# Expert weights loaded piece by piece under the last query tile of attention

## The chip, the cores and the metric

The kernel runs on one core of a Trainium2 chip. The metric is device time in microseconds of one execution. Three runs of the kernel before took 543.79 to 545.84 us, median 545.56. The profile is of one further execution, which took 544.66 us.

## The reference

The input is one sequence of 1024 tokens of width 256, in 32-bit floats. Four blocks follow one another, each added to what it got: `x = x + f(layernorm(x))`.

1. A state-space mixer (input projection, causal convolution, chunked scan with two heads of 128) followed by a gated feed-forward net of width 1024.
2. A product with the mean-scaled sum of eight 256 x 256 factors, plus a bias.
3. Causal attention whose 32 query heads share 8 key and value heads of width 64. Since a group of four query heads is summed over before the product with the keys, it is attention with 8 heads.
4. A mixture of 8 experts. A router takes the softmax over eight logits and keeps the two best experts of each token; each expert computes `silu(x w1) * (x w3)` of width 704 and multiplies it by `w2`; the two results are added with the router's weights.

```
g = einsum('th,eih->tei', x, w1);  u = einsum('th,eih->tei', x, w3)
a = silu(g) * u
y = einsum('tei,ehi->teh', a, w2);  out = einsum('te,teh->th', combine, y)
```

## The kernel before, in words

Tokens lie in 8 tiles of 128 (TT = 8). Every engine has its own instruction list, and the lists meet in semaphores: `wait_ge(s, n)` holds an engine until semaphore s has reached n. The engine SP issues nearly all DMAs, in the order in which they are written, and they share one hardware queue. GpSimd (POOL) issues the indirect ones on a queue of its own.

**Attention** goes over 32 steps m (STEPS), four pairs of heads for each query tile i. In step m TensorE writes the scores of a pair (`scores`, L1690 and L1696), VectorE takes the row maxima (L1247), ScalarE the exponentials (L795), TensorE transposes them (L1711), ScalarE and VectorE copy them out of PSUM (L803, L1253), and two steps later TensorE multiplies them with the values (`attended`, L1726). Queries are split into a high and a low part, `q_hi` and `q_lo`, by GpSimd (`split_queries`, L579 and L581), one query tile ahead. When all eight sums of a query tile are known, VectorE takes the reciprocals and spreads them over columns, `inv_cols` (L1261), TensorE transposes these (L1738), and ScalarE copies the result to `inv_rows` (L809). VectorE multiplies the attended values by them (`zT`, L1269, and for the last tile in two parts L1277), TensorE applies the output projection (L1747), and VectorE adds the result to the residual x (L1282).

**Routing** follows tile by tile, mixed into the attention steps of the next tiles: normalisation, logits (L1762), choice, counts (L1771, L1772), slots (L1327 to L1333, L1314 to L1319). GpSimd scatters the normalised rows of a tile to the slots of their two experts in the DRAM tensor `expert_in` (L606, two scatters for a tile). When all 16 scatters have landed (L449) SP loads the first two slot tiles (L446).

**The expert loop** goes over 23 slot tiles. For each, TensorE transposes the loaded rows (L1812), ScalarE and VectorE split the transposed rows (L876, L1391), and TensorE computes gate and up projection (L1824) and the down projection (L1844). The weights w1 and w3 of the tile's expert are also split, by ScalarE into a high part (`weights_hi`, L869) and by VectorE into a low one (`weights_lo`, L1405), both an iteration ahead. Before the first expert's weights are split, ScalarE waits for the table of experts (`s_eid`), all 16 loads of w1 and w3 (`s_e13`), all nine stores to the output (`s_out`) and the last logits. TensorE waits for the same 16 loads, then runs 40 dummy matmuls (`keep_busy`, L1464), waits for the table, runs 24 more and waits for the first slot tile.

**Memory.** Two large tensors in SBUF are used over and over. `early`, 22528 columns, in the end holds w1 of the 8 experts (columns 0 to 11263) and w3 (11264 to 22527), 1408 columns for an expert of either. In attention its columns 17408 to 18431 hold `inv_rows` and `inv_cols`, and 18432 to 22527 the high part of the keys, 1024 columns for a pair of heads. So w3 of experts 0 to 3 can be loaded while attention runs, experts 4 and 5 cover the reciprocals (and 5 a little of the keys of the first two pairs), 6 and 7 lie on keys alone. `mid`, 12288 columns, in the end holds the down weights `ew2`, 1536 columns for an expert. In attention its columns 0 to 4095 hold the queries before their split, 4096 to 8191 the low part of the keys, and 8192 to 12287 the values. Of the 1536 columns of an expert 1280 come in one load for each expert, and the last 256, for 64 partitions only, in one load for all experts (L441, called the tail below).

**SP's order around the change** (L411 to L441): after the last projection the 8 loads of w1 and the first 4 of w3, then a store for each finished output tile up to tile 6, each waiting for its tile (`s_x3`), then w3 of experts 6 and 7 and the down weights of 0 and 1 when the scores that read the memory under them are done (`s_sc`), then w3 of 4 and 5 when the last tile's `zT` is done (`s_zT`), then the last output tile, then the remaining six down weights and the tail when the last attended product is done (`s_pv`).

Of the kernel before, what the change touches and what calls it, by code (L numbers as in the profile page):

```python
# [28 lines left out]
ALU = mybir.AluOpType  # L29
# [3 lines left out]
P = 128  # L33
T = 1024
TT = T // P
D = 256
KD = D // P
# [11 lines left out]
HEADS = 8  # L49
# [3 lines left out]
QB = QKV // P  # L53
E = 8
I = 704
IH = I // 2
IB = (I + P - 1) // P
ILAST = I - (IB - 1) * P
# [15 lines left out]
def build(nc, x_in, small_in, const_in, w_in, w_out, f_w13, f_w2, factors, ffn_bias, wq, wk, wv, wo,  # L74
          gate, m_w1, m_w3, m_w2, m_w2t, out):
    slots_in = nc.dram_tensor("expert_in", [SLOT_TILES * P, SLOT_W], F32, kind="Internal").ap()
    with ExitStack() as ctx:
# [59 lines left out]
        qkv_src = [early[:, c:c + KD * QKV] for c in (WQ_AT, kv_at, kv_at + KD * QKV)]  # L137
        inv_rows = early[:, R_AT:R_AT + QB * P]
        inv_cols = early[:, R_AT + QB * P:K_AT]
        ew1 = view(early, 0, E, KD * I)  # L140
        ew3 = view(early, E * KD * I, E, KD * I)

# [185 lines left out]
        PAIRS = HEADS // 2  # L328
# [12 lines left out]
        def score_banks(u):  # L341
            m, h = divmod(u, 2)
            return 2 * h if m // PAIRS >= GT else 2 * (m % 2) + h

        def inv_bank(i):
            return 6 + (i + 1) % 2 if i < TT - 1 else 0

# [37 lines left out]
        def _(sp):  # L385
# [27 lines left out]
            sp.wait_ge(s_qd, vector_fills(FILLS - 1))  # L413
            early_w3 = (R_AT - E * KD * I) // (KD * I)
            below_k = -(-(K_AT - E * KD * I) // (KD * I))
            for e in range(E):
                sp.dma_start(ew1[:, e], m_w1[:, e]).then_inc(s_e13, 16)
            for e in range(early_w3):
                sp.dma_start(ew3[:, e], m_w3[:, e]).then_inc(s_e13, 16)

            sp.dma_start(out[T:, :], pad[:, 0:D]).then_inc(s_out, 16)
            for t in range(TT - 1):
                sp.wait_ge(s_x3, t + 1)
                sp.dma_start(out[t * P:(t + 1) * P, :], x[:, t, :]).then_inc(s_out, 16)

            for e in range(below_k, E):
                pairs_over = -(-(E * KD * I + (e + 1) * KD * I - K_AT) // T)
                sp.wait_ge(s_sc, (TT - 1) * HEADS + 2 * min(pairs_over, PAIRS))
                sp.dma_start(ew3[:, e], m_w3[:, e]).then_inc(s_e13, 16)
            sp.wait_ge(s_sc, TT * HEADS)  # L430
            for e in range(2):
                sp.dma_start(ew2[:, e, 0:(IB - 1) * D], m_w2[:, e]).then_inc(s_e2, 16)
            sp.wait_ge(s_zT, TT + 1)
            for e in range(early_w3, below_k):
                sp.dma_start(ew3[:, e], m_w3[:, e]).then_inc(s_e13, 16)
            sp.wait_ge(s_x3, TT)
            sp.dma_start(out[(TT - 1) * P:T, :], x[:, TT - 1, :]).then_inc(s_out, 16)
            sp.wait_ge(s_pv, TT * HEADS // 2)
            for e in range(2, E):
                sp.dma_start(ew2[:, e, 0:(IB - 1) * D], m_w2[:, e]).then_inc(s_e2, 16)  # L440
            sp.dma_start(mid[0:ILAST, :].rearrange("p (e r) -> p e r", e=E)[:, :, (IB - 1) * D:],  # L441
                         m_w2t).then_inc(s_e2, 16)

            def load_slots(i, b):
                tile = nc.sync.value_load(region[0:1, bass.ds(i, 1)], min_val=0, max_val=SLOT_TILES - 1)
# [193 lines left out]
        def _(act):  # L639
# [165 lines left out]
            def reciprocal_rows(i):  # L805
                act.wait_ge(s_inv_tr, i + 1)
                if i >= 1:
                    act.wait_ge(s_zT, i)
                nc.scalar.copy(inv_rows, ps[:, inv_bank(i), :]).then_inc(s_inv, 1)  # L809

            def routed_feature_major(i):
                act.wait_ge(s_rT, i + 1)
# [110 lines left out]
        def _(dve):  # L923
# [331 lines left out]
            def reciprocals(i):  # L1255
                dve.wait_ge(s_pr, (i + 1) * HEADS)
                c = slice(i * HEADS, (i + 1) * HEADS)
                if i >= 1:
                    dve.wait_ge(s_inv_tr, i)
                link(V.reciprocal(pinv[:, c], psums[:, c]))  # L1260
                V.tensor_copy(inv_cols.rearrange("p (n d) -> p n d", n=HEADS),  # L1261
                              pinv[:, c].unsqueeze(2).broadcast_to([P, HEADS, DH])).then_inc(s_pinv, 1)

            def attended_normalised(i):
                dve.wait_ge(s_inv, i + 1)
                dve.wait_ge(s_pv, (i + 1) * PAIRS)
                if i >= 1:
                    dve.wait_ge(s_ao, i)
                V.tensor_tensor(zT.rearrange("p a b -> p (a b)"), ps[:, 6 + i % 2, :], inv_rows,  # L1269
                                ALU.mult).then_inc(s_zT, 1)  # L1270

            def last_normalised():
                dve.wait_ge(s_inv, TT)
                dve.wait_ge(s_ao, TT - 1)
                for c, m in ((slice(0, (QB - 1) * P), STEPS - 2), (slice((QB - 1) * P, QB * P), STEPS - 1)):
                    dve.wait_ge(s_pv, m + 1)
                    V.tensor_tensor(zT.rearrange("p a b -> p (a b)")[:, c], ps[:, attended_bank(m), c],  # L1277
                                    inv_rows[:, c], ALU.mult).then_inc(s_zT, 1)

            def add_attention(i):  # L1280
                dve.wait_ge(s_ao, i + 1)
# [176 lines left out]
        def _(pe):  # L1458
# [272 lines left out]
            def reciprocals_transposed(i):  # L1731
                pe.wait_ge(s_pinv, i + 1)
                if i == TT - 1:
                    pe.wait_ge(s_pr, TT * HEADS)
                elif i >= 1:
                    pe.wait_ge(s_cnt_read, i)
                for pair in range(PAIRS):
                    last = nc.tensor.transpose(ps[:, inv_bank(i), pair * P:(pair + 1) * P],  # L1738
                                               inv_cols[:, pair * P:(pair + 1) * P], ident)
                last.then_inc(s_inv_tr, 1)  # L1740

            def attention_out(i):
# [211 lines left out]
```

## Time and profile before

| what | value |
|---|---|
| runs | 543.79, 545.56, 545.84 us |
| profiled execution | 544.66 us |
| its span, first to last instruction | 542.8 us |
| TensorE matmul busy | 507.2 us, 93% of the span |
| TensorE weight load busy | 417.1 us, 77% |
| VectorE busy | 350.3 us, 65% |
| ScalarE busy | 277.8 us, 51% |
| GpSimd busy | 182.8 us, 34% |
| mean granted TensorE clock | 0.98 of full speed |
| moved by DMA | 47.47 MB, 87 GB/s over the span |

Busy time counts instructions that compute; issue of DMAs, waits and register work are not in it. Matmuls are pipelined, and their ends are modelled, so a busy TensorE isn't TensorE at its peak. Times in all views are microseconds from the start of the span. The releaser of a wait is inferred from semaphore events. The granted clock is a share of 2.4 GHz: 1.00 is 2.4 and 0.50 is 1.2 GHz, and a mean in between is a stretch that has both.

### The profile page before, as it was taken

The numbers are of one execution on the slowest core, as the hardware profiler recorded it, in microseconds if no ns is written. First come the engines' busy times: TensorE is split into PE (matmuls) and PEld (weight loads), VectorE is DVE, ScalarE is ACT, GpSimd is POOL, SyncE is SP. The second block draws the span as 40 slices with busy tenths as digits, with TensorE's granted clock in tenths as the row PEclk, the third lists the DMA queues.
The fourth block names the chain that finished last, engine by engine and source line by source line (L and its number), as shares of the span: only waits on it lengthen the run. The fifth ranks groups of instructions, "written<-read, shape, count | busy, mean of one in ns | idle before, by whom it ended". The sixth has DMA issues, their size and how long they took to land.

```text
span 542.8 us, 10008 instructions
## 1 busy us (share of the span) xinstructions
PE 507.2 (93%) x3307; PEld 417.1 (77%) x3308; DVE 350.3 (65%) x859; ACT 277.8 (51%) x520; POOL 182.8 (34%) x235
## 2 busy tenths in 40 slices
PE   8989989989989998989999999748999999999994
PEld 5648968978968866767778888637888888888883
DVE  5976879448447346656767676716677777777760
ACT  2594544235123356655657554306666667766651
POOL 3028549973022033332332110300333333333332
PEclk9999999999999999999999999869999999999998
DMA  8999020000010079000000006950222122222211
GB/s 324 402 339 317 3 79 0 1 1 0 2 40 0 1 277 381 32 31 21 11 32 21 12 21 221 361 146 21 41 40 30 30 37 39 39 39 39 29 18 22
DMA packets 25813, 47.47 MB, mean 87 GB/s; under 512 B 2224, under 2 KB 21168, under 8 KB 25392
## 3 DMA queue, kind: packets, MB, share of 16 engines
q1 hardware_dynamic: 21408, 41.76, 22.0%
q0 software_dynamic: 4080, 5.15, 6.4%
q8 instruction: 22, 0.36, 0.3%
q10 hardware_dynamic: 288, 0.08, 0.1%
q14 instruction: 15, 0.12, 0.1%
HBM read 32.01 MB, written 14.98 MB: 87 GB/s over the span
## 4 chain that ended last, share of the span: by engine, by line
PE 83%; ACT 5%; DVE 5%; DMA 3%; issue 2%; POOL 1%; POOLq 0%; SPq 0%; ACTq 0%; DVEq 0%
PE ps L1824 16%; PE ps L1844 11%; PE ps L1606 8%; PE ps L1711 6%; PE ps L1696 6%; PE ps L1726 6%; PE ps L1669 4%; PE ps L1635 4%; PE ps L1747 3%; PE ps L1832 3%; PE ps L1501 3%; PE ps L1673 2%; PE ps L1690 1%; PE ps L1588 1%; DMA work<-expert_in 1%
## 5 line engine op out<-in xcount | busy, mean ns | idle before, releaser
L1824 PE MATMUL ps<-split,xsT 128*128 128x512 f32 (+1 forms) x414 | 95.6, 385 | 1.0 <-DVE split L1405 1.0
L1824 PEld LDWEIGHTS ps<-split,xsT 128*128 128x128 f32 x414 | 76.4, 192 | 13.5 <-issue 1.2
L1405 DVE TENSOR_TENSOR split<-early,split 128x1408 fp32r<-128x1408 f32 x46 | 72.7, 1622 | 6.2 <-ACT split L869 5.8
L625 POOL TENSOR_TENSOR rstd<-mhalf 128x1 f32<-128x1 f32 x23 | 21.7, 943 | 129.7 <-ACT work L865 129.7
L1844 PE MATMUL ps<-mid,work 128*128 x276 | 63.4, 379 | 0.8 <-ACT work L858 0.8
L869 ACT CAST split<-early 128x1408 fp32r x46 | 62.6, 1365 | 0.8 <-issue 0.8
L1247 DVE TENSOR_REDUCE nmax<-ps 128x1 f32<-128x128 f32 (+7 forms) x64 | 45.5, 752 | 21.2 <-PE ps L1696 20.9
L1844 PEld LDWEIGHTS ps<-mid,work 128*128 128x128 f32 x276 | 52.0, 190 | 7.0 <-issue 1.0
L1387 DVE TENSOR_TENSOR work<-work,ps 128x704 f32<-128x704 f32 x23 | 20.4, 888 | 44.9 <-PE ps L1824 44.9
L854 ACT ACTIVATE work<-ps 128x704 f32<-128x704 f32 x22 | 16.8, 762 | 48.4 <-PE ps L1824 48.4
L626 POOL DMA_INDIRECT out<-work,slot_i x23 | 35.8, 1557 | 4.1 <-issue 1.7
L795 ACT ACTIVATE work<-ps,nmax 128x128 f32<-128x128 f32 (+7 forms) x48 | 35.9, 752 | 1.9 <-DVE nmax L1247 1.9
L803 ACT COPY work<-ps 128x512 f32<-128x512 f32 (+3 forms) x32 | 16.2, 506 | 34.1 <-PE ps L1711 33.3
L1711 PE MATMUL ps<-cst,work 128*128 128x128 f32 x216 | 31.5, 278 | 0.8 <-ACT rows L803 0.3
L1711 PEld LDWEIGHTS ps<-cst,work 128*128 128x128 f32 x216 | 24.2, 141 | 6.2 <-ACT work L795 4.0
L767 ACT ACTIVATE work<-ps 128x512 f32<-128x512 f32 x16 | 9.6, 598 | 36.0 <-PE ps L1606 36.0
L606 POOL DMA_INDIRECT expert_in<-rows,slot_i x16 | 16.2, 1014 | 30.7 <-DVE rows L1319 27.9
L586 POOL TENSOR_TENSOR rstd<-veps,mhalf 128x1 f32<-128x1 f32 x8 | 4.5, 564 | 60.2 <-DVE veps L1291 60.2
L579 POOL CAST q_hi<-mid 128x128 fp32r<-128x128 f32 x32 | 9.9, 310 | 41.0 <-PE ps L1696 40.5
L1464 PE MATMUL ps<-neg_s,ident_b 128*128 128x256 bf16 x135 | 20.3, 313 | 3.5 <-DMA early<-m_w 2.2
L1501 PE MATMUL ps<-rows,early 128*128 128x512 f32 x48 | 21.7, 599 | 0.6 <-ACT rows L655 0.6
L1726 PE MATMUL ps<-work,mid 128*64 128x128 f32 x288 | 19.3, 278 | 2.8 <-ACT early L809 2.7
(255 smaller groups left out, 1128.7 us busy)
## 6 DMA issues: line engine op xcount, KB each, us to landing
early<-m_w SPq DMA_DIRECT2D x16, 704.0 KB, 8.7
expert_in<-pad SPq DMA_DIRECT2D x8, 1040.0 KB, 12.2
mid<-m_w SPq DMA_DIRECT2D x8, 640.0 KB, 9.4
work<-expert_in SPq DMA_DIRECT2D x23, 130.0 KB, 2.9
early<-factors SPq DMA_DIRECT2D x1, 2048.0 KB, 11.6
early<-wq SPq DMA_DIRECT2D x1, 2048.0 KB, 15.8
mid<-f_w SPq DMA_DIRECT2D x1, 2048.0 KB, 20.5
rows<-x_in SPq DMA_DIRECT2D x4, 256.0 KB, 3.7
```

Of the source, the lines that this page charges most:

```text
L626: nc.gpsimd.indirect_dma_start(out=out, out_offset=bass.IndirectOffsetOnAxis(ap=dest_now[:, b:b + 1], axis=0), in_=ey[:, b], in_offset=Non ...
L795: nc.scalar.activation(probs[u % 4][:, 0:w], score_row(u), ACT.Exp, bias=nmax[:, u:u + 1], accum_out=psums[:, u:u + 1]).then_inc(s_pr, 1)
L869: nc.scalar.copy(split_w[0][:, :, w * I:(w + 1) * I], expert_w(e, w)).then_inc(s_whi[w], 1)
L1247: V.tensor_reduce(nmax[:, u:u + 1], score_row(u), AX_X, ALU.max, negate=True).then_inc(s_max, 1)
L1405: V.tensor_tensor(lo, expert_w(e, w), hi.bitcast(F32), ALU.subtract).then_inc(s_wlo[w], 1)
L1501: last = mm(ps[:, 2 + q % 4, :], win_sb[:, k, fb * P:(fb + 1) * P], hT[:, k, g * GW:(g + 1) * GW], start=(k == 0), stop=(k == KD - 1))
L1606: last = mm(ps[:, 2 + 2 * w + q % 2, :], fw13_split[pw][:, w * KD + k, f * P:(f + 1) * P], hT_split[ph][:, k, g * GW:(g + 1) * GW], start= ...
L1696: last = mm(ps[:, banks[h] + a, 0:w], q[half, pair, :], k[half, pair, a * 512:a * 512 + w], start=(part == 0 and a < diag), stop=(part == ...
L1711: last = nc.tensor.transpose(ps[:, pT_banks(u) + j // 4, (j % 4) * P:(j % 4 + 1) * P], probs[u % 4][:, j * P:(j + 1) * P], ident)
L1726: last = mm(ps[h * DH:(h + 1) * DH, attended_bank(m), pair * P:(pair + 1) * P], v_sb[:, j, n * DH:(n + 1) * DH], pT[(2 * m + h) % 4][:, j ...
L1824: last = mm(up_flat[:, c0:c1], xsT[px][b][:, k, :], split_w[pw][:, k, c0:c1], start=(k == 0 and px == pw), stop=(k == KD - 1 and px == 1))
L1844: last = mm(ps[:, 6, 0:D], eaT[:, b, c, :], we[:, c, :], start=(c == 0), stop=(c == IB - 1))
```

## The change

SP's order is rewritten from the point where the finished output tiles are stored. Tiles 0 to 5 are stored as before. Then the down weights and the remaining w3 weights are issued in pieces, each behind a wait for what lies under it: the down weights of experts 0 and 1 when all queries are split (`s_qs`), those of 2, 3 and 4 and w3 of 4 to 7 when the last query tile's scores of the pairs of keys under them are done, w3 of 4 and 5 also when `zT` of tile 6 is done. Output tile 6 is stored next, then come the down weights of experts 5 to 7 and the tail behind the last attended product, and last the store of output tile 7.

So that w3 of experts 4 and 5 can go before the last tile's reciprocals are used, these get another place: `inv_rows` and `inv_cols` of tile 7 lie in `work`, columns 5120 to 6143, where the split queries were. The four places that write or read them take the place from two new functions.

```diff
--- before.py
+++ after.py
@@ -137,6 +137,7 @@
         qkv_src = [early[:, c:c + KD * QKV] for c in (WQ_AT, kv_at, kv_at + KD * QKV)]
         inv_rows = early[:, R_AT:R_AT + QB * P]
         inv_cols = early[:, R_AT + QB * P:K_AT]
+        inv_last = slice(5120, 5120 + QB * P), slice(5120 + QB * P, 5120 + 2 * QB * P)
         ew1 = view(early, 0, E, KD * I)
         ew3 = view(early, E * KD * I, E, KD * I)
 
@@ -342,6 +343,12 @@
             m, h = divmod(u, 2)
             return 2 * h if m // PAIRS >= GT else 2 * (m % 2) + h
 
+        def inv_rows_of(i):
+            return inv_rows if i < TT - 1 else work[:, inv_last[0]]
+
+        def inv_cols_of(i):
+            return inv_cols if i < TT - 1 else work[:, inv_last[1]]
+
         def inv_bank(i):
             return 6 + (i + 1) % 2 if i < TT - 1 else 0
 
@@ -413,33 +420,45 @@
             sp.wait_ge(s_qd, vector_fills(FILLS - 1))
             early_w3 = (R_AT - E * KD * I) // (KD * I)
             below_k = -(-(K_AT - E * KD * I) // (KD * I))
+            assert (below_k * KD * I + E * KD * I) <= K_AT + (PAIRS - 1) * T
+            below_k_lo = QB * T // (IB * D)
+            below_v = 2 * QB * T // (IB * D)
             for e in range(E):
                 sp.dma_start(ew1[:, e], m_w1[:, e]).then_inc(s_e13, 16)
             for e in range(early_w3):
                 sp.dma_start(ew3[:, e], m_w3[:, e]).then_inc(s_e13, 16)
 
             sp.dma_start(out[T:, :], pad[:, 0:D]).then_inc(s_out, 16)
-            for t in range(TT - 1):
+            for t in range(TT - 2):
                 sp.wait_ge(s_x3, t + 1)
                 sp.dma_start(out[t * P:(t + 1) * P, :], x[:, t, :]).then_inc(s_out, 16)
 
+            def down_weights(e):
+                sp.dma_start(ew2[:, e, 0:(IB - 1) * D], m_w2[:, e]).then_inc(s_e2, 16)
+
+            sp.wait_ge(s_qs, STEPS)
+            for e in range(below_k_lo):
+                down_weights(e)
+            for pair in range(PAIRS):
+                sp.wait_ge(s_sc, (TT - 1) * HEADS + 2 * (pair + 1))
+                for e in range(below_k_lo, below_v):
+                    if -(-((e + 1) * IB * D - QB * T) // T) == pair + 1:
+                        down_weights(e)
+                if pair == PAIRS - 2:
+                    sp.wait_ge(s_zT, TT - 1)
+                    for e in range(early_w3, below_k):
+                        sp.dma_start(ew3[:, e], m_w3[:, e]).then_inc(s_e13, 16)
             for e in range(below_k, E):
-                pairs_over = -(-(E * KD * I + (e + 1) * KD * I - K_AT) // T)
-                sp.wait_ge(s_sc, (TT - 1) * HEADS + 2 * min(pairs_over, PAIRS))
                 sp.dma_start(ew3[:, e], m_w3[:, e]).then_inc(s_e13, 16)
-            sp.wait_ge(s_sc, TT * HEADS)
-            for e in range(2):
-                sp.dma_start(ew2[:, e, 0:(IB - 1) * D], m_w2[:, e]).then_inc(s_e2, 16)
-            sp.wait_ge(s_zT, TT + 1)
-            for e in range(early_w3, below_k):
-                sp.dma_start(ew3[:, e], m_w3[:, e]).then_inc(s_e13, 16)
+            sp.wait_ge(s_x3, TT - 1)
+            sp.dma_start(out[(TT - 2) * P:(TT - 1) * P, :], x[:, TT - 2, :]).then_inc(s_out, 16)
+            sp.wait_ge(s_pv, TT * HEADS // 2)
+            for e in range(below_v, E):
+                down_weights(e)
+            sp.dma_start(mid[0:ILAST, :].rearrange("p (e r) -> p e r", e=E)[:, :, (IB - 1) * D:],
+                         m_w2t).then_inc(s_e2, 16)
             sp.wait_ge(s_x3, TT)
             sp.dma_start(out[(TT - 1) * P:T, :], x[:, TT - 1, :]).then_inc(s_out, 16)
-            sp.wait_ge(s_pv, TT * HEADS // 2)
-            for e in range(2, E):
-                sp.dma_start(ew2[:, e, 0:(IB - 1) * D], m_w2[:, e]).then_inc(s_e2, 16)
-            sp.dma_start(mid[0:ILAST, :].rearrange("p (e r) -> p e r", e=E)[:, :, (IB - 1) * D:],
-                         m_w2t).then_inc(s_e2, 16)
 
             def load_slots(i, b):
                 tile = nc.sync.value_load(region[0:1, bass.ds(i, 1)], min_val=0, max_val=SLOT_TILES - 1)
@@ -806,7 +825,7 @@
                 act.wait_ge(s_inv_tr, i + 1)
                 if i >= 1:
                     act.wait_ge(s_zT, i)
-                nc.scalar.copy(inv_rows, ps[:, inv_bank(i), :]).then_inc(s_inv, 1)
+                nc.scalar.copy(inv_rows_of(i), ps[:, inv_bank(i), :]).then_inc(s_inv, 1)
 
             def routed_feature_major(i):
                 act.wait_ge(s_rT, i + 1)
@@ -1258,7 +1277,7 @@
                 if i >= 1:
                     dve.wait_ge(s_inv_tr, i)
                 link(V.reciprocal(pinv[:, c], psums[:, c]))
-                V.tensor_copy(inv_cols.rearrange("p (n d) -> p n d", n=HEADS),
+                V.tensor_copy(inv_cols_of(i).rearrange("p (n d) -> p n d", n=HEADS),
                               pinv[:, c].unsqueeze(2).broadcast_to([P, HEADS, DH])).then_inc(s_pinv, 1)
 
             def attended_normalised(i):
@@ -1266,7 +1285,7 @@
                 dve.wait_ge(s_pv, (i + 1) * PAIRS)
                 if i >= 1:
                     dve.wait_ge(s_ao, i)
-                V.tensor_tensor(zT.rearrange("p a b -> p (a b)"), ps[:, 6 + i % 2, :], inv_rows,
+                V.tensor_tensor(zT.rearrange("p a b -> p (a b)"), ps[:, 6 + i % 2, :], inv_rows_of(i),
                                 ALU.mult).then_inc(s_zT, 1)
 
             def last_normalised():
@@ -1275,7 +1294,7 @@
                 for c, m in ((slice(0, (QB - 1) * P), STEPS - 2), (slice((QB - 1) * P, QB * P), STEPS - 1)):
                     dve.wait_ge(s_pv, m + 1)
                     V.tensor_tensor(zT.rearrange("p a b -> p (a b)")[:, c], ps[:, attended_bank(m), c],
-                                    inv_rows[:, c], ALU.mult).then_inc(s_zT, 1)
+                                    inv_rows_of(TT - 1)[:, c], ALU.mult).then_inc(s_zT, 1)
 
             def add_attention(i):
                 dve.wait_ge(s_ao, i + 1)
@@ -1736,7 +1755,7 @@
                     pe.wait_ge(s_cnt_read, i)
                 for pair in range(PAIRS):
                     last = nc.tensor.transpose(ps[:, inv_bank(i), pair * P:(pair + 1) * P],
-                                               inv_cols[:, pair * P:(pair + 1) * P], ident)
+                                               inv_cols_of(i)[:, pair * P:(pair + 1) * P], ident)
                 last.then_inc(s_inv_tr, 1)
 
             def attention_out(i):
```

## Rows read from the trace of the kernel before

**Rows 1.** Windows: busy per engine (instructions), then TensorE clock, DMA share, GB/s.
```profile
345.00:350.00 5.00, 4.07 (x25) 3.06 (x26) 3.21 (x15) 1.33 (x2) 1.92 (x2) 0.71 1.00 399
350.00:355.00 5.00, 4.75 (x41) 3.89 (x39) 3.16 (x2) 1.49 (x2) 0.00 (x0) 0.95 1.02 422
355.00:360.00 5.00, 0.00 (x0) 0.00 (x0) 0.00 (x0) 0.00 (x0) 0.00 (x0) 0.73 1.01 181
360.00:365.00 5.00, 2.98 (x9) 2.19 (x10) 1.70 (x8) 0.75 (x2) 0.00 (x0) 0.50 0.03 7
```

**Rows 2.** The chain that ended last, 340 to 420 us: start, us, what.
```profile
346.72 6.40 DMA expert_in<-rows,slot_i
...
354.16 6.89 DMA work<-expert_in
...
361.10 0.70 PE ps L1812 x2
...
362.23 0.43 DVE xsT L1391
...
362.71 0.69 PE ps L1812 x2
363.39 4.78 PE ps L1824 x12
...
379.74 3.82 PE ps L1824 x18
```

**Rows 3.** SP's timeline, 270 to 362 us: start, us, what.
```profile
337.93 1.39 SPq L435 DMA_DIRECT2D early<-m_w  x2
340.42 0.34 SPq L437 DMA_DIRECT2D out<-rows  x1
340.81 3.63 SPq L440 DMA_DIRECT2D mid<-m_w  x6
344.48 0.67 SPq L441 DMA_DIRECT2D mid<-m_w2t  x1
```

**Rows 4.** DMA issues around 342-347, 338, 317-320, 364-420 us, then all of early.
```profile
mid<-m_w2t SPq DMA_DIRECT2D x1, 512.0 KB, 16.3
expert_in<-rows,slot_i POOLq DMA_INDIRECT x4, 6.5
...
early<-m_w SPq DMA_DIRECT2D x1, 704.0 KB, 4.0
...
expert_in<-rows,slot_i POOLq DMA_INDIRECT x2, 2.5
...
work<-expert_in SPq DMA_DIRECT2D x9, 130.0 KB, 2.8
...
DMA to landing us min/median/max: 4.0/8.7/19.3
```

**Rows 5.** Timelines of GpSimd and TensorE (two rows), 296 to 375 us.
```profile
306.26 0.46 POOL L581 TENSOR_TENSOR q_lo<-mid,q_hi 128x128 fp32r<-128x128 f32 x1
...
324.46 0.62 PE L1696 MATMUL ps<-k_lo,q_hi 64*128 64x512 f32 x4
...
335.60 1.97 PE L1726 MATMUL ps<-rows,mid 128*64 128x128 f32 x32
```

**Rows 6.** Timelines of ScalarE and VectorE, 296 to 373 us.
```profile
348.00 0.19 ACT L896 COPY veps<-mhalf 128x1 f32<-128x1 f32 x1 [3.24 <-DVE eid L1378]
...
350.37 3.16 DVE L1405 TENSOR_TENSOR split<-early,split 128x1408 fp32r<-128x1408 f32 x2 [1.76 <-ACT split L869]
```

**Rows 7.** TensorE's timeline, 300 to 375 us; in brackets idle before and releaser.
```profile
343.36 0.37 PE L1772 MATMUL ps<-rt,cst 128*128 128x8 f32 x2
345.93 8.83 PE L1464 MATMUL ps<-neg_s,ident_b 128*128 128x256 bf16 x64 [2.20 <-DMA early<-m_w]
```

**Rows 8.** Groups by line and shape, 300-329 and 329-355 us: count, busy, mean ns.
```profile
L1711 PE MATMUL ps<-cst,work 128*128 128x128 f32 x54 | 7.3, 277 | 0.1
...
L1711 PE MATMUL ps<-cst,work 128*128 128x128 f32 x8 | 1.1, 280 | 0.0
```

## Prediction

> **What bounds the kernel now.** I read the share of busy time per engine first: TensorE is busy in 93% of the span and leads the chain of work that ended last, so only a stretch in which TensorE stands still can give back much. The windows show one such stretch, between attention and the expert loop: from 355 to 360 us no engine computes at all, while the DMA engines are fully busy [rows 1]. Then I followed the chain through it [rows 2]. The last scatter of the routed rows lands 6.40 us after its start, the load of the first expert tile, which may start only then, takes 6.89 us, and two transposes with a ScalarE and a VectorE copy between them lead to the first expert matmul at 363.39. SP's timeline says what fills the DMA engines meanwhile: from 337.93 on it issues experts 4 and 5 of the w3 weights, the last output tile, six down-weight loads and the down-weight tail, last of all at 344.48 [rows 3]. The tail lands 16.3 us later, at 360.8, and the tile load, behind it on the same queue, at 361.05. Both waits of the chain are short when nothing else moves: tile 5's scatters, into idle queues, land in 2.5 us, tile loads inside the expert loop in 2.8 [rows 4]. So 4 us in the scatter and 4 us in the tile load are other transfers' time.
>
> **What moves.** The waits that the new order puts ahead of each piece are met at these times, none of which the change touches: the last query is split at 306.72, the last score is done at 325.08, the last attended product at 337.57 [rows 5]. Scores of the last query tile's first three pairs lie between the first two. So down weights of experts 0 and 1 go at about 307, those of 2 and 3 and the w3 weights of 4 and 5 pair by pair behind them, and down expert 4 with w3 experts 6 and 7 at 325.1. By the 422 GB/s of a full queue [rows 1] a down load of 0.655 MB (640 KB in the rows) takes 1.55 us and a w3 load of 0.721 MB 1.7: these nine loads need 5 x 1.55 + 4 x 1.7 = 14.6 us of transfer in the 30 us from 307 to 337.6. All can land before the last attended product. Moved past SP's queue are only output tiles 6 and 7; nobody but the final count of stores waits for them.
>
> After 337.57 there remain three down loads and the tail. One load into an idle queue lands 4.0 us after issue [rows 4]: 337.65 + 4.0 = 341.65, two more at 1.55 make 344.8. The tail of 0.524 MB goes slower: the 355 to 360 window, mostly the tail, ran at 181 GB/s [rows 1], so 0.524 MB takes 2.9 us at least; with half a microsecond of mixed end I take 3.4, landing at 348.2 (bounds 347 to 349.5). That is 12.6 us before the 360.8 of now.
>
> The last output tile is ready at the same 340.4 as now [rows 3], but now stands behind the tail. The tile load behind the tail landed 0.3 us after it; a store I allow up to 2: 348.5 to 351.5, taken 349.2. This is a new wait, because ScalarE counts all nine stores before it splits the first expert's weights. Now ScalarE begins at 348.00 with the table of experts, and VectorE ends the second half at 350.37 + 3.16 = 353.53 [rows 6]. So the halves end 5.53 us after ScalarE starts: 349.2 + 5.53 = 354.7. Queued behind them on VectorE is the copy of the first tile's transpose, 0.43, then 0.7 us of transpose to the first expert matmul [rows 2], with small gaps: store landing + 6.7, that is 355.9. If the store landed by 348.00, it would cost nothing.
>
> **The scatter and the tile load.** The last scatter still starts at 346.72: VectorE's routing chain and GpSimd before it have no DMA in them that the change moves. Alone it would land at 349.2; as slow as now, at 353.2 [rows 4]. By then only the tail (until 348.2) shares the engines, so I stay near the clean row and take 350.2. The Trainium skill's page "DMA: Bandwidth & Descriptors", section "Queues, rings and completion order", says that each DMA engine takes turns between its queues packet by packet. By that rule a scatter pays little for a full queue beside it, and would land at about 349.2 here; the trace of now disagrees, since the four scatters beside full queues took 6.5 us and not 2.5. SP needs 1.04 us from scatter to issue (353.12 to 354.16), the load 2.8: it lands at 350.2 + 1.04 + 2.8 = 354.0 (353.1 to 357.1), against 361.05. From landing to first expert matmul it is 2.34 us now [rows 2], 2.0 if the transposes run at the full clock: 356.0 (355.1 to 359.4). Both paths, by store and by tile load, end at 356.0, and the first expert matmul moves from 363.39 by 7.4 us. Bounds by rows: 4.0 (scatter as slow as now) to 8.3.
>
> **The clock.** Now 12 matmuls take 4.78 us there [rows 2], in a stretch with the granted clock at 0.50, the lower level of 1.2 GHz, after TensorE had stood still from 354.8 to 361.1 [rows 1]. In the loop 18 take 3.82; by columns (12 x 512 of 8448) the 12 are 2.8 at 2.4 GHz. So 0 to 2.0 us more can come back. The 64 dummy matmuls ahead start at 345.93 now, after 2.2 us of waiting for the w3 loads, and end at 354.76 [rows 7]; with the weights there they follow the routing at once, from 343.73. Of the 8.83 us that they take now part runs at the lower clock; I reckon 7.3 us, which ends them near 351, as the table of experts that the last 24 also wait for is there by ScalarE's start at 348.00 [rows 6]. TensorE then idles about 3 us, transposes, waits once more: shorter than now, but 2.2 us of waiting at 343.7 was already followed by a fall to 0.5 in the next stretch (345 to 350 has mean 0.71) [rows 1]. I take 0.7 of the 2.0.
>
> **Costs at nothing.** Reciprocals of the last tile go to the place of the split queries: same two operations, same shapes, one ScalarE and one VectorE copy; the wait that makes them safe (all exponentials) is there already. Cost 0; the rows know no price by place. What hides the early loads is attention, whose engines don't wait for them. If loads slowed it, it would show where loads already run beside it: from 329 to 355, with full queues, the 128x128 transposes of L1711 took 280 ns, against 277 in 300 to 329 [rows 8], 1%. On the 31 us from 307 to 338 that bounds the loss at 0.3 us; I take 0. After 372 us the expert loop is bound by TensorE and moves as a whole.
>
> **Sum.** 7.4 + 0.7 = 8.1 us. The profiled execution took 544.66 us with a span of 542.8 (1.9 lies around it): 536.6. The median of the runs is 0.9 higher, at 545.56, with runs from 543.79; I place the forecast between the two references, at 536.9.
>
> **Rivals.**
> - The tail holds nothing: scatter clean, store in time, and TensorE stays at 2.4 GHz. Gain 8.3 + 2.0 = 10.3, 534.4. For it: the tail is done by 348. Against: the scatter at 346.72 overlaps it, and the store comes after it. That rule of the Trainium skill (same page and section) would make the scatter clean. Chance 0.17.
> - The scatter stays slow, at 6.5 us, because it is queued while loads and tail still drain. First matmul at 359.4, clock low as now: gain 4.0, 540.7. For it: all four scatters of now, both tiles', were slow and the tile 6 scatters, at 342.2, still meet full loads. Against: the engines are empty for the last 2 to 3 us of it. Chance 0.15.
> - Slower: the last store, now behind down weights and tail, becomes the bound through ScalarE's count of stores. Each microsecond past 348 then moves the first expert matmul by one, at landing + 6.7; above 356.7 the kernel is slower than now. At 19.3 us to landing, the longest of a weight load behind others [rows 4], it lands at 359.7 and the matmul starts at 366.4: 3.0 lost, 547.7. Against: that load stood behind eleven others, this store behind four, of which the first has landed soon after it is issued. Chance 0.04.
> - The change doesn't do what it says: SP is held at one of its new waits, in the order of its queue, and the early pieces go no earlier than now. Then the time stays at 545.3. Against: SP's new waits are all met in the order in which they stand (306.7, 325.1, 337.6). Chance 0.05.
>
> **How the numbers follow.** The forecast, a gain of 6 to 9.5 us (535.2 to 539.5 with the two references), has 0.59. The range takes in the clean and the slow-scatter rival, and half a microsecond of run spread at each end: 533.6 to 541.3. About 0.5% (2.7 us) is what a measurement can tell here; the first three cases (0.59 + 0.17 + 0.15) are all faster by more, 0.91 less 0.01 for a slow scatter with a late store; same 0.06, slower 0.04.
>
> **What would show it.** Right: no idle wait of TensorE for the w3 weights at 343.7; the nine loads issued from 307 on, the last four transfers from 337.6; the tail landing near 348; the last scatter in 2.5 to 4 us; tile loads in under 3 us; first expert matmul near 356, and 12 matmuls in under 4.8 us. ScalarE's first cast of expert weights later than 348.9 shows the store's new wait. Wrong would be: scatter at 6 us, casts starting past 352, or slower transposes and scores between 307 and 338.

## The result, and the profile after

The changed kernel takes 536.34 us (median of 4 runs, 535.38 to 536.91) against 544.67 us (4 runs) of the kernel before: 8.3 us or 1.5% less from median to median. The ratio estimated from the runs is 0.9862, 95% interval 0.983 to 0.9893, that is 5.8 to 9.3 us less. The forecast was 536.9, with a range from 533.6 to 541.3. The profiled execution took 535.96 us, its span 534.1 (before 544.66 and 542.8).

In what follows, "before" is the kernel before and "after" the changed kernel. Lines of the compute engines stand 19 lower in the file of after: L1843 of after is L1824 of before, L888 is L869, L1424 is L1405, L1831 is L1812. The kernels below have shifts of their own, between none and 22.

SP's timeline of after (start, us, line, issue); it answers to [rows 3]:

```profile
306.79 6.61 SPq L437 DMA_DIRECT2D mid<-m_w  x4
322.57 0.80 SPq L450 DMA_DIRECT2D early<-m_w  x2
325.19 0.33 SPq L437 DMA_DIRECT2D mid<-m_w  x1
325.56 0.92 SPq L452 DMA_DIRECT2D early<-m_w  x2
329.01 0.34 SPq L454 DMA_DIRECT2D out<-rows  x1
337.66 1.28 SPq L437 DMA_DIRECT2D mid<-m_w  x3
338.98 0.67 SPq L458 DMA_DIRECT2D mid<-m_w2t  x1
340.47 0.36 SPq L461 DMA_DIRECT2D out<-rows  x1
```

Nine loads are now issued beneath attention, from 306.79 to 326.5. Four of them, w3 of experts 6 and 7 and the down weights of 0 and 1, already were, though later, as SP's timeline of before shows:

```profile
329.34 0.92 SPq L429 DMA_DIRECT2D early<-m_w  x2
330.31 1.21 SPq L432 DMA_DIRECT2D mid<-m_w  x2
```

The other five, 3.4 MB, are new there, and only three down loads, the tail and the last store follow the last attended product. How long those took is in the DMA issues of after, 337 to 348 us (KB each, us from issue to landing; [rows 4] for before), with the first tile loads from 347 to 356 us as the last line:

```profile
mid<-m_w2t SPq DMA_DIRECT2D x1, 512.0 KB, 8.5
out<-rows SPq DMA_DIRECT2D x1, 128.0 KB, 7.2
expert_in<-rows,slot_i POOLq DMA_INDIRECT x4, 4.4
...
work<-expert_in SPq DMA_DIRECT2D x3, 130.0 KB, 2.1
```

The tail is there at 338.98 + 8.5 = 347.5, 13.3 us earlier than before. The chain that ended last, which answers to [rows 2] (start, us, what):

```profile
346.77 3.21 DMA expert_in<-rows,slot_i
...
351.02 2.14 DMA work<-expert_in
...
353.21 0.46 PE ps L1831 x2
...
354.10 0.44 DVE xsT L1410
...
354.57 0.69 PE ps L1831 x2
355.26 3.87 PE ps L1843 x12
...
363.08 4.13 PE ps L1843 x18
```

The scatter starts where it did, 0.05 us later, and takes 3.21 us for 6.40; the tile load takes 2.14 for 6.89. The first expert matmul starts at 355.26 for 363.39, 8.1 us earlier, and the 12 matmuls take 3.87 for 4.78.

ScalarE's and VectorE's timelines of after, for [rows 6], and TensorE's, for [rows 7] (in brackets the idle time before and who ended it):

```profile
348.04 0.19 ACT L915 COPY veps<-mhalf 128x1 f32<-128x1 f32 x1 [3.23 <-DVE eid L1397]
...
350.60 3.16 DVE L1424 TENSOR_TENSOR split<-early,split 128x1408 fp32r<-128x1408 f32 x2 [1.94 <-ACT split L888]
...
335.65 1.97 PE L1745 MATMUL ps<-rows,mid 128*64 128x128 f32 x32
343.63 4.53 PE L1483 MATMUL ps<-neg_s,ident_b 128*128 128x256 bf16 x40
348.58 2.79 PE L1483 MATMUL ps<-neg_s,ident_b 128*128 128x256 bf16 x24 [0.42 <-DVE region L1401]
353.21 0.44 PE L1831 MATMUL ps<-cst,work 128*128 128x128 f32 x2 [1.84 <-DMA work<-expert_in]
```

ScalarE still starts with the table of experts, so the last store, landed at 340.47 + 7.2 = 347.7, didn't hold it. The last attended product starts at 335.65 for 335.60 [rows 5]: that the 3.4 MB more beneath attention cost anything is not to be seen, since three executions of the changed kernel differ by 0.2 us at this place (table below). TensorE no longer waits for the w3 loads at 343.7.

The granted clock, in windows of after with the columns of [rows 1]:

```profile
345.00:347.00 2.00, 2.00 (x20) 1.79 (x19) 1.76 (x9) 0.00 (x0) 1.19 (x2) 1.00 1.12 233
...
352.00:353.00 1.00, 0.00 (x0) 0.00 (x0) 1.00 (x2) 0.00 (x0) 0.00 (x0) 1.00 0.52 133
...
355.00:356.00 1.00, 1.00 (x5) 0.81 (x4) 0.29 (x1) 0.37 (x1) 0.00 (x0) 0.50 0.06 16
...
358.00:359.00 1.00, 1.00 (x6) 0.80 (x6) 0.00 (x0) 0.00 (x0) 0.00 (x0) 1.00 0.45 121
```

The clock still falls to 0.50, the level of 1.2 GHz, after TensorE's 1.84 us of waiting for the tile and nearly a microsecond for the split of its transpose, but is back at 2.4 GHz before the 12 matmuls end.

### The profile page after: what moved, and what is told of

It reads as the page before. It is cut to its first block, busy times and chain, and to the rows that moved or that the text cites. A ratio compares the mean times of both kernels' runs of the same rounds, so it can differ in the third digit from the quotient of the medians.

```text
span 534.1 us, 10009 instructions
## 1 busy us (share of the span) xinstructions
PE 504.5 (94%) x3307; PEld 415.5 (78%) x3308; DVE 350.4 (66%) x859; ACT 277.8 (52%) x520; POOL 182.8 (34%) x235
## 4 chain that ended last, share of the span: by engine, by line
PE 84%; ACT 5%; DVE 5%; issue 2%; DMA 2%; POOL 1%; POOLq 0%; SPq 0%; ACTq 0%; DVEq 0%
PE ps L1843 16%; PE ps L1863 11%; PE ps L1625 8%; PE ps L1730 6%; PE ps L1715 6%; PE ps L1745 6%; PE ps L1688 4%; PE ps L1654 4%; PE ps L1766 3%; PE ps L1851 3%; PE ps L1520 3%; PE ps L1692 2%; PE ps L1709 1%; PE ps L1607 1%; PE ps L1831 1%
## 5 line engine op out<-in xcount | busy, mean ns | idle before, releaser
L1843 PE MATMUL ps<-split,xsT 128*128 128x512 f32 (+1 forms) x414 | 94.7, 382 | 1.0 <-DVE split L1424 1.0
L1843 PEld LDWEIGHTS ps<-split,xsT 128*128 128x128 f32 x414 | 75.8, 190 | 13.2 <-issue 1.2
L1424 DVE TENSOR_TENSOR split<-early,split 128x1408 fp32r<-128x1408 f32 x46 | 72.7, 1622 | 6.4 <-ACT split L888 6.0
L888 ACT CAST split<-early 128x1408 fp32r x46 | 62.7, 1365 | 1.0 <-issue 1.0
L822 ACT COPY rows<-ps 128x512 f32<-128x512 f32 (+3 forms) x32 | 16.3, 508 | 10.7 <-PE ps L1730 10.2
```

The source lines that it names most:

```text
L822: nc.scalar.copy(pT[u % 4][:, 0:w], ps[:, pT_banks(u), 0:w]).then_inc(s_pT, 1)
L888: nc.scalar.copy(split_w[0][:, :, w * I:(w + 1) * I], expert_w(e, w)).then_inc(s_whi[w], 1)
L1424: V.tensor_tensor(lo, expert_w(e, w), hi.bitcast(F32), ALU.subtract).then_inc(s_wlo[w], 1)
L1843: last = mm(up_flat[:, c0:c1], xsT[px][b][:, k, :], split_w[pw][:, k, c0:c1], start=(k == 0 and px == pw), stop=(k == KD - 1 and px == 1))
```

## Experiments

Runs of one kernel scatter by 1.5 to 6.6 us here; a microsecond that is lost or won in one stage is read more surely from the stage. The table gives, for each kernel, the start of the last attended products (32 matmuls on the chain), the start of the second expert's 18 matmuls, the difference, and the ratio of its runs to those of the kernel before that were taken beside them. It ends at the second expert's matmuls because there the first tile's clock and splits have had their effect; what follows took 170.7 to 171.1 us in the profiles of before, after, and the two best kernels below.

| kernel | attended | second expert | stage, us | ratio, 95% interval |
|---|---|---|---|---|
| before | 335.67 | 372.12 | 36.45 | 1 |
| after | 335.72 | 363.08 | 27.36 | 0.9862 (0.983 to 0.9893) |
| after, again | 335.95 | 363.12 | 27.17 | 0.9836 (0.9784 to 0.9889) |
| after, third time | 335.82 | 362.99 | 27.17 | 0.9851 (0.982 to 0.9883) |
| new place only | 335.87 | 373.07 | 37.20 | 1.0015 (0.9988 to 1.0042) |
| new order without the place | 334.22 | 365.46 | 31.24 | 0.9946 (0.9926 to 0.9967) |
| before, tile loads on ScalarE's queue | 335.72 | 372.53 | 36.81 | 1.0009 (0.9984 to 1.0035) |
| before, more dummies | 336.97 | 370.88 | 33.91 | 0.9962 (0.9942 to 0.9982) |
| after, store first | 335.81 | 365.98 | 30.17 | 0.9899 (0.9847 to 0.9952) |
| after, more dummies | 335.92 | 361.87 | 25.95 | 0.984 (0.9795 to 0.9886) |
| after, tail in two | 335.54 | 362.60 | 27.06 | 0.986 (0.9807 to 0.9913) |
| after, tail in two and more dummies | 334.29 | 359.89 | 25.60 | 0.9816 (0.9786 to 0.9845) |

### The new place alone

The four places of the reciprocals as in the change, SP's order as before.

> The kernel before with the last tile's reciprocals in the place of the split queries, and SP's order as it was. Theory A (the gain of the change comes from the order of the transfers alone; the place costs nothing): within 0.5 us of the kernel before, last attended product at 337.6, first expert matmul at 363.4. Theory B (the new place itself saves or costs time): the last tile's reciprocal copies or the product with them differ by over 0.1 us, and the time moves by more than 1 us.

The ratio is 1.0015 (0.9988 to 1.0042): no difference that these runs can tell from nothing, though the medians, 544.03 and 542.91, lie further apart than theory A allows. The profile decides about the place: the last tile's two copies took 0.43 and 0.59 us and the two parts of the product 0.56 and 0.29, at the old place and at the new. The first expert matmul came at 364.37 and not at 363.4, behind a tile load of 7.89 us instead of 6.89, which goes to other columns of `work`. So the place costs and gives nothing by itself. Its use is that it lets w3 of experts 4 and 5 go early, which the next kernel prices.

### The new order without the place

```diff
-                if pair == PAIRS - 2:
-                    sp.wait_ge(s_zT, TT - 1)
-                    for e in range(early_w3, below_k):
-                        sp.dma_start(ew3[:, e], m_w3[:, e]).then_inc(s_e13, 16)
...
+            sp.wait_ge(s_zT, TT + 1)
+            for e in range(early_w3, below_k):
+                sp.dma_start(ew3[:, e], m_w3[:, e]).then_inc(s_e13, 16)
             sp.wait_ge(s_pv, TT * HEADS // 2)
```

> The changed kernel without the new place: reciprocals stay where they were, so w3 of experts 4 and 5 go only behind the last tile's zT, ahead of the last three down loads, the tail and the last store. That leaves 1.44 MB more for the end of attention. Theory A (the end is set by when SP's queue has drained: tail, then last store, then ScalarE's casts): 1.44 MB at 420 GB/s is 3.4 us, tail at 350.9 instead of 347.5, store at 351.1, ScalarE's first cast 3 us later than its 349.1, first expert matmul 351.1 + 6.7 = 357.8, so 2.5 us slower than the changed kernel and 5.5 us faster than before. Theory B (only the scatter matters, and it is clean whenever the early loads are gone): scatter in 3.2 us as in the changed kernel, same time as the changed kernel, 8 us faster than before.

It gains, but far less: 0.9946, and a stage of 31.24 us, 4 us more than after and 5 less than before. Rows of its DMA issues (335 to 345 us), ScalarE's timeline and its chain:

```profile
out<-rows SPq DMA_DIRECT2D x1, 128.0 KB, 10.8
...
350.89 0.19 ACT L914 COPY veps<-mhalf 128x1 f32<-128x1 f32 x1 [7.57 <-DMA out<-rows]
...
357.51 4.00 PE ps L1842 x12
```

Here the rival's mechanism of the prediction is at work in full view: ScalarE waits 7.57 us for the store that stands behind 3.9 MB, and starts 0.16 us after the store landed at 339.92 + 10.81 = 350.73. The prediction's price, store landing plus 6.7, gives 357.43; measured is 357.51. Counted from the start of the span theory A's times (351.1 and 357.8) are met within 0.4 us, but attention ended 1.5 us earlier in this execution: from there each came about 1.2 us later than expected, and the loss to after is 4 us and not 2.5. What made the queue that much longer the run doesn't show. Theory B falls with its premise: the last scatter was not clean but took 6.0 us. Even so the transposes of the first tile began at 354.38, ahead of VectorE's split, which the store had delayed.

### Tile loads on a queue of their own, kernel before

```diff
-            for b in range(2):
-                load_slots(b, b)
...
+            act.wait_ge(s_scat, TOP * TT * 16)
+            for b in range(2):
+                tile = nc.scalar.value_load(region[0:1, bass.ds(b, 1)], min_val=0, max_val=SLOT_TILES - 1)
+                act.dma_start(xs[:, b], slots_in[bass.ts(tile, P), :]).then_inc(s_xs[b], 16)
```

> The kernel before, with only the first two slot tile loads issued by ScalarE, on a queue of its own, behind its casts of the first expert's weights. All other transfers as before, so tail and scatter as before (360.8 and 353.1). Theory A (the load took 6.9 us because it stands behind the tail in one queue): it lands 2.5 to 3.5 us after its issue at about 354, near 357, first expert matmul near 359.5, 4 us faster than before. Theory B (it is slow because the 16 DMA engines are shared, whatever the queue): lands near 361, time as before within 1 us.

Nothing came of it: 1.0009. The chain of this kernel, and its DMA issues from 345 to 366 us:

```profile
354.45 7.23 DMA work<-expert_in
...
mid<-m_w2t SPq DMA_DIRECT2D x1, 512.0 KB, 16.9
work<-expert_in ACTq DMA_DIRECT2D x2, 130.0 KB, 6.9
```

The tail, issued at 344.59, landed at 361.5, and the tile, on another queue, at 361.68. So my theory A falls: the load was not slow because it stood behind the tail in a queue. What it shares with the tail on either queue is the DMA engines, whose share of busy time was 1.01 from 355 to 360 us in before [rows 1]; whether the engines themselves held it or something behind them, this run can't tell. The Trainium skill's page "DMA: Bandwidth & Descriptors", section "Issuing engines are not separate DMA queues", says that DMAs from the scalar, sync and gpsimd engines run on the same 16 DMA engines and interleave, and that issuing from several saves only issue time; this run agrees, with 7.23 us against 6.89.

### The last store first, changed kernel

```diff
+            sp.wait_ge(s_x3, TT)
+            sp.dma_start(out[(TT - 1) * P:T, :], x[:, TT - 1, :]).then_inc(s_out, 16)
             sp.wait_ge(s_pv, TT * HEADS // 2)
...
-            sp.wait_ge(s_x3, TT)
-            sp.dma_start(out[(TT - 1) * P:T, :], x[:, TT - 1, :]).then_inc(s_out, 16)
```

> The changed kernel with the last output tile stored ahead of the last three down loads and the tail, as in the kernel before, so these go 3 us later (340.8 instead of 337.7) and the tail lands near 350.7. ScalarE can't be held by the store then. Theory A (transfers in flight slow the scatter and the tile load on whatever queue they are): scatter lands at 351.5 to 353.2, the tile at 355 to 357, first expert matmul 2 to 4 us later than in the changed kernel. Theory B (a queue is slowed only by what stands in it): scatter as in the changed kernel, in 3.2 us, the tile load issued at 351.0 lands at 353.2 or a little later, time as the changed kernel within 0.5 us.

Its stage is 30.17 us, 2.8 more than after. Its chain:

```profile
346.87 5.37 DMA expert_in<-rows,slot_i
...
353.27 1.99 DMA work<-expert_in
...
357.60 4.42 PE ps L1843 x12
```

The loads went out at 340.95 instead of 337.66, the tail landed at 342.40 + 9.2 = 351.6, and the scatter, on GpSimd's own queue, took 5.37 us instead of 3.21 and landed at 352.2, while the tile load after it found empty engines and took 1.99. Theory A's times are met: scatter at 352.2, tile at 355.3, first expert matmul 2.3 us later than in after, though the tail came 0.9 us later than forecast and the tile load, behind it, was not slowed at all. Theory B falls: the scatter has a queue of its own and was slowed by 2.2 us. The change's choice to put the last store last, and so the loads 3.3 us earlier, is worth 2.8 us of the stage.

### The clock: dummy matmuls in the waits

In the kernel before, 56 more dummies ahead of the first tile and 6 between its transposes and its first matmul; in the changed kernel 14 and 6.

```diff
-                    keep_busy(24, 0)
+                    keep_busy(24 + 14, 0)
...
             expert_x(0, 0)
+            keep_busy(6, 0)
             pe.wait_ge(s_exT, 1)
```

> The kernel before with 56 more dummy matmuls ahead of the first slot tile and 6 between its transposes and the first expert matmul, in time in which TensorE only waited. Theory A (part of the gain is the clock): granted clock 1.00 at the first expert matmuls, the 12 in 2.8 instead of 4.8 us, transposes 0.45 instead of 0.7, together 2.2 to 2.5 us faster than before. Theory B (these matmuls are held by their operands, not by the clock): the 12 still take over 4 us, time as before within 0.7 us.

> The changed kernel with 14 more dummy matmuls ahead of the first slot tile and 6 between its transposes and the first expert matmul. Theory A (what is left of the clock's cost is 1 us): granted clock 1.00 over the first expert matmuls, the 12 in 2.8 instead of 3.87 us, the second transposes in 0.45 instead of 0.69, 1.0 to 1.3 us faster than the changed kernel. Theory B (the dummies end too late or the clock falls all the same): within 0.4 us of the changed kernel.

The kernel before gets 0.38% faster (0.9962, 0.9942 to 0.9982), 2.5 us in the stage. The first row below is of its chain. The changed kernel gets 1.2 us shorter in the stage, its next two rows; over all runs 0.984 can't be told from the 0.9836 of the changed kernel beside it (medians 535.23 and 534.79), so its gain is read from the stage alone.

```profile
364.16 2.77 PE ps L1824 x12
```

```profile
340.67 7.93 DMA out<-rows
...
355.13 2.79 PE ps L1843 x12
```

The windows from 355 to 358 us, first of after and then of after with more dummies (columns of [rows 1]):

```profile
355.00:358.00 3.00, 3.00 (x10) 2.42 (x9) 0.85 (x4) 0.37 (x1) 0.00 (x0) 0.58 0.20 50
```

```profile
355.00:358.00 3.00, 3.00 (x16) 2.48 (x15) 0.91 (x5) 0.43 (x2) 0.00 (x0) 1.00 0.20 44
```

The 12 matmuls take 2.8 us in both kernels with dummies, as worked out by columns. The granted clock of those three microseconds rose from 0.58 to 1.00; in the kernel before it was 0.50 from 358 to 367 us, and with the dummies 1.00 from 350 to 369. So the lower clock had held them, and filling TensorE's waits kept it up. In the changed kernel with dummies the chain passes through the last store: it landed at 348.6, later than the table of experts, and held ScalarE until 348.76, about 0.5 us longer than the table would have. So the store is at the edge of binding in the changed kernel: it landed at 347.7 and 348.0 in two executions of after, and at 348.6 here.

### The tail in two loads

The rows of experts 0 to 4 go behind the last scores, those of 5 to 7 stay at the end.

```diff
+            down_tail(0, below_v)
             sp.wait_ge(s_x3, TT - 1)
...
+            down_tail(below_v, E)
```

> The changed kernel with the tail in two loads: the rows of experts 0 to 4 go behind the last scores, those of 5 to 7 at the end, so the last load is 3/8 as large. Theory A (scatter and tile load are slowed by whatever the DMA engines still carry, and then VectorE's second half of the expert weights binds): last load lands near 345.5 instead of 347.5, scatter in 2.6 instead of 3.2 us, but the first expert matmul only 0.3 us earlier, since VectorE's split ends at 353.8; time within 0.5 us of the changed kernel. Theory B (the way from scatter to tile is the bound): first expert matmul 0.6 us or more earlier.

The stage is 27.06 us, 0.1 to 0.3 less than after; the ratio is no different. ScalarE starts with the table, and VectorE's split stands on the chain, as theory A says, and the first expert matmul starts at 354.67. But the same chain is found in two further executions of after, whose tail is whole, with starts at 355.07 and 354.69 (next section). So the run shows that a shorter tail gains nothing that can be measured, and not that it took the transfers off the path.

### Both together

> The changed kernel with both: the tail in two loads and the 20 more dummy matmuls. Theory A (store and clock are all that transfers and waiting still cost after the change): store landed before 347, so ScalarE starts with the table of experts at 348.0 and not at 348.8 as where only the dummies were added; the 12 matmuls in 2.8 us; second expert's first matmul at 361.0 to 361.5 instead of 363.1, 1.5 to 2 us faster than the changed kernel. Theory B (one of the two already gave all there is): second expert's first matmul at 361.8 or later, 1.2 us or less.

> The changed kernel once more, on the chip of the three runs beside it, so that they can be set against it. Expected: as in its first profile, 8 us (1.5%) faster than the kernel before, first expert matmul 17.6 us after the last attended product, the 12 matmuls in 3.9 us.

> The changed kernel, on the chip of the run beside it: 8 to 9 us faster than the kernel before, the 12 first expert matmuls in 3.9 to 4.1 us.

The kernel with both runs in 534.08 us (6 runs, 532.44 to 534.35), the changed kernel beside it in 535.69 (6 runs, 534.48 to 536.90): the ranges don't meet, and 1.6 us is what theory A has. The stage is 25.60, 1.6 to 1.8 less than after, and 0.35 less than with the dummies alone, so most of the gain is the clock's; what the tail in two adds is too little to be shown. From its timeline of ScalarE and its chain:

```profile
346.62 0.19 ACT L918 COPY veps<-mhalf 128x1 f32<-128x1 f32 x1 [3.23 <-DVE eid L1400]
...
353.15 2.79 PE ps L1846 x12
```

It is the fastest of the kernels run, 0.9816 of the kernel before. Its profile flatters it by the 1.4 us by which attention ended earlier in that execution; the stage doesn't.

The two repeats of after were 8.5 and 8.0 us faster than the kernel before, from median to median, as expected. But their chains don't pass through scatter and tile load as in the first profile of after. That of the first repeat:

```profile
348.27 0.19 ACT veps L915
...
352.37 1.62 DVE split L1424
...
355.07 4.10 PE ps L1843 x12
```

ScalarE starts with the table of experts, VectorE ends the split at 353.99 (353.86 in the other repeat), and only then does it copy the first tile's transpose. In the first profile of after the copy began at 354.10, when the split had ended 0.3 us earlier. So in the changed kernel the way through the table and the way through the tile load end within half a microsecond of each other, and the store lands within half a microsecond of the table. Quicker transfers alone would, by these profiles, gain no more than that.

The 12 matmuls took 4.10 and 4.36 us, not 3.9 and 3.9 to 4.1. They started earlier, at 355.07 and 354.69 for 355.26, but ended at 359.17 and 359.05 for 359.13. From 355 to 357 the granted clock was 0.50 in all three profiles, so what the start gained went into more matmuls at 1.2 GHz.

## Why the prediction was right, point by point

- **The stretch and its cause.** Right: transfers in flight made scatter and tile load long, and with 2.5 MB instead of 5.9 MB behind the last attended product they are short. In the chain 3.2 us come from the scatter, 4.75 from the tile load, 0.2 from transposes, 0.9 from the 12 matmuls: 9.0 at the second expert, of which 8.7 show in the span and 8.3 in the medians. The rest after the stage was 0.3 us longer in this profile (171.0 for 170.7). That the median came within 0.6 us of the forecast is partly luck, since runs of after alone lie 1.5 us and more apart.
- **The reason given for the tile load.** Wrong: "behind it on the same queue". The load on ScalarE's queue took 7.23 us, so the queue's order is not what held it. The forecast survived since the change empties engines and queue alike.
- **When the waits are met, and what hides the loads.** Right: nine loads issued from 306.79 on, no wait that delays them, and no measurable loss in attention: the 128x128 transposes took 277 ns from 307 to 329 us with the loads beside them, as in before without [rows 8].
- **Tail.** Forecast landing 348.2, measured 347.5, with the four transfers issued within 2.0 us.
- **Last store.** Mis-sized: forecast at 349.2, 1.2 us of delay for ScalarE. It landed 0.2 us behind the tail, at 347.7, and cost nothing in this profile; with more dummies it landed at 348.6 and cost 0.5. The mechanism and the 6.7 us from store to matmul are right, as the order without the new place shows (350.73 to 357.51). The slower rival would have needed a landing past 356.7.
- **Scatter.** Forecast 3.5 us, measured 3.21. The rule of the Trainium skill that was weighed there ("DMA: Bandwidth & Descriptors", "Queues, rings and completion order": turns packet by packet), by which a scatter is hardly slowed by a neighbouring queue, is not borne out: 2.5 us alone, 3.2 beside the tail's end, 5.4 where the tail landed at 351.6, 6.4 in before.
- **Tile load.** Mis-sized on the safe side: 2.8 from the loop, 2.14 measured, with next to nothing moving beside it.
- **First expert matmul.** 355.26 for 356.0: the scatter landed 0.2 us and the tile another 0.7 us earlier than forecast, and the way through the transposes took 0.1 longer.
- **Two paths that end together.** Right in that the path by ScalarE and VectorE's split and the path by the tile load end together, but the first is started by the table of experts and not by the store. By the prediction's own price, 348.0 + 6.7, it leads to a first expert matmul at 354.7; the repeats have 354.7 and 355.1.
- **Clock.** Forecast 0.7 of the possible 2.0, measured 0.9 in the first profile, and 0.7 and 0.4 in the repeats, where the matmuls started earlier. That the clock would fall again was right; that the rest was to be had by dummies the runs showed.
- **The rest.** Reciprocals in a new place, at 0: right, with the same times at either place. Without the new place 4 us of the stage are lost. The ends of the range, 533.6 and 541.3, lie 0.3 and 0.1 us further out than half a microsecond beyond the two rivals (534.4 and 540.7); nothing hangs on it.

## What to carry to other kernels

Where a short chain of small, dependent transfers stands between two stages, count what else the DMA engines carry at that moment, on all queues: moving bulk loads earlier, under compute that doesn't wait for them, shortened such a chain by 8 us, moving the small transfer to another queue by nothing. Issue each piece of a shared buffer when the last reader of that piece is done, and look for what blocks only a few columns of it; giving those a home elsewhere was worth 4 us here. And after a wait is gone, look at the matmul clock on its far side: 20 dummies in the remaining gaps gave another microsecond of the stage, which the times of whole runs showed only together with the split tail.

## What the runs showed of the hardware

A scatter that takes 2.5 us alone took 3.2 to 6.9 us beside bulk loads of another queue, and a tile load that takes 2.0 to 2.1 us took 6.9 to 7.9, on the tail's own queue and on another. The tile load landed 0.2 to 0.3 us behind the tail (361.05 behind 360.8; on the other queue 361.68 behind 361.5). That is no rule for every small transfer: in before the last scatter landed at 353.1, 7.7 us ahead of the tail. The tail, 64 partitions wide, ran at 181 to 233 GB/s with the DMA share at 1.0 to 1.1, against 422 for 128-partition loads. The Trainium skill's page "SBUF — State Buffer", section "Door 1: The DMA port swizzle", says that partitions 0 to 63 reach only 8 of the 16 ports, half the rate; both windows, in which other transfers also ran, agree. Whether its narrowness alone holds up its neighbours wasn't tried.
